# Cross attention loops: half blocks of keys between all score tiles, two turned rows in other PSUM banks, turns moved into attend; softmax copies first in L2a

## The chip, the cores and the metric

The kernel runs on one core of one Trainium2 chip. The metric is device time in microseconds (us) of one launch, measured over several runs; the median is what counts. A profile of one further execution, taken by the hardware profiler, gives the rows that are read below.

## The reference, cut to what matters

The reference is a residual network of four layers (L0 to L3), each with cross attention, self attention and a feed forward part, on x of 128 x 512 and a context of 2048 x 512, all in float32. The change touches three of its twelve parts:

```
# L2 cross attention (L3 is the same with an RMS norm of q and k in place of the rotation)
q = rope(layernorm(x) @ wq)        # 32 heads of 128
k = rope(ctx @ wk)                 # 8 heads of 128; each serves 4 query heads
v = ctx @ wv
p = softmax(q k^T / sqrt(128) + mask)       # 128 x 2048 for each head
x = x + (p v) @ wo
# L2 self attention: 32 heads of 16 over the 128 rows, causal, then @ wo.T
```

## The kernel before

The work is written by hand as one instruction stream for each engine; semaphores order the streams. `Phase` counts the events of a stretch by the name of their PSUM bank or buffer: `filled` and `drained` are waits for an event, and `room` waits until the bank's event before has been drained. An event list (`scores`, `project`, `turned`, `attend`) thus also says in which order a bank is used. There are eight PSUM banks of 128 x 512 float32; banks 0 to 3 are called `wide` in the profile, 4 to 7 `bank`.

`CrossAhead` runs L2x (`rope` true) and L3x. Both go over eight groups of one key head with its four query heads. The first group's projections stand ahead of the loop, seven turns of the loop follow, and the last group's softmax and output stand behind it. One turn g of the loop on TensorE (`group(g)` in `pe`) is, in order:

- score tiles (4, 5) to 15 of group g (`pe_tiles`, L2094): 128 keys by 512 columns (four heads of 128 queries) each, written in turn to banks 0 and 1. VectorE adds the mask to each (`dve_scores`, L2272), and takes a running maximum after each second one (L2283);
- between them, the projection of the keys of group g+1, in blocks of 512 keys: blocks 0 and 1 in halves (`pe_half_keys`), blocks 2 and 3 whole (`pe_keys`); all are recorded under line L246. In L2x two units of the values of L3x (`ahead3.pe`, L293) are computed here too;
- `mT`: the maximum is turned (four transposes, L239), VectorE reduces it (`dve_max`), and `mB` turns it back as a row for all partitions (`pe_max`, L1674). Both are in bank 6. ScalarE copies the row out (`act_max`, L2218). VectorE subtracts it from the scores in five pieces of 2, 2, 4, 4 and 4 tiles (`dve_shifts`, L2298), and ScalarE takes the exponential of each (`act_exps`, L2224);
- the queries of group g+1 (`pe_queries`, L246), also in bank 6;
- attend (`pe_attend`, L2123): for each of 16 key tiles four products of probabilities and values, into banks 2 and 3. After tiles 9, 11 and 13 the rotated or normed keys of g+1 are turned (`pe_keys_T`, L239);
- the fourth block of keys and the queries are turned, then the output of attend (`pe_heads_T`, bank 6), each copied out by ScalarE (L2213, L1820, L1848); then score tiles 0 to 3 of g+1, and the output projection (`pe_out`, L1736).

VectorE does the rotation of L2x in `keys(j)` (L1869 to L1873) or the norm of L3x (L1940), and the queries (L1920 at the end in L3x).

`L2Attn` (L2a) is the self attention in eight groups of four heads. On TensorE, turn g computes the scores of group g+1, turns the queries of g+2, computes one unit of the values of L3x (`ahead3.pe`, L293), turns the probabilities of g, and attends for g-1 (L2420). On ScalarE, turn g takes the exponential of g, copies the turned queries, copies the unit of values (L301) and starts its store (L304), and then copies the turned probabilities of g-1 (L2468).

Of the kernel before, what the change touches and what calls it, by code (L numbers as in the profile page):

```python
# [26 lines left out]
ACT = mybir.ActivationFunctionType  # L27
# [3 lines left out]
P = 128  # L31
# [4 lines left out]
GROUPS = 8  # L36
# [1957 lines left out]
class CrossAhead(CrossAttention):  # L1994
# [15 lines left out]
    def phases(self):  # L2010
        k = self.k
        scores = [("load_v", "load_v")] + [(f"s{t}", str(t % 2)) for t in range(KT)]
        scores += [("max", "key_max"), ("mT", "6"), ("mB", "6")]
        scores += [(f"shift{j}", "shift") for j in range(len(self.PIECES))]
        scores += [(f"exp{j}", "exp") for j in range(len(self.PIECES))]
        project = [("load_q", "load_q"), ("q", "6"), ("load_k", "load_k")] + [(f"k{b}", str(2 + b)) for b in self.BLOCKS]
        if not self.rope:
            project += [("q_sq", "q_squares"), ("q_var", "q_var"), ("q_rs", "q_rstd")]
            for b in self.BLOCKS:
                project += [(f"k_sq{b}", "k_squares"), (f"k_var{b}", "k_var"), (f"k_rs{b}", "k_rstd")]  # L2020
        turned = [(f"kT{b}", str(self.TURN_BANK[b])) for b in self.BLOCKS] + [("qT", "6")]
        attend = [("o0", "2"), ("o1", "3"), ("oT", "6"), ("load_wo", "load_wo")]
        self.first = self.p = Phase(k, [("load_mask", "load_mask"), ("load_tab", "load_rope"), ("ones", "ones_column"), ("a0", "6")]
                                    + ([] if self.rope else [("a1", "0"), ("a2", "1")]) + LN_EVENTS + project + turned)
        pair = [("a0", "0"), ("a1", "1")] if self.rope else []
        self.body = Phase(k, scores + pair + project + turned + attend + [("part", "part_done")], GROUPS - 1)
        tail = [(f"a{j}", str((4, 5)[j % 2])) for j in range(5)] if self.rope else []
        self.last = self.y = Phase(k, scores + tail + attend + [("y", "7")])
        if self.rope:
            self.ahead.host(self.first, "a0", [31])  # L2030
            k.ahead3.host(self.body, "a0", range(0, 14, 2))
            k.ahead3.host(self.body, "a1", range(1, 14, 2))
            for j in range(5):
                k.ahead3.host(self.last, f"a{j}", [14 + j])
        else:
            for j in range(3):
                self.ahead.host(self.first, f"a{j}", [29 + j])
# [67 lines left out]
    def pe_keys_T(self, pe, ph, b, g=0):  # L2105
# [2 lines left out]
        pe.wait_ge(*ph.room(f"kT{b}", g))  # L2108
        self.turn(pe, self.k.ps(self.TURN_BANK[b]), self.keys[:, 512 * b:512 * b + 512], 4).then_inc(ph.fill(f"kT{b}"), 1)

    def pe_attend(self, pe, ph, g=0, between=None):

        k = self.k
        pe.wait_ge(*ph.loaded("load_v", g))
        starts = {a: j for j, (a, b) in enumerate(self.PIECES)}
        for j in range(2):
            pe.wait_ge(*ph.room(f"o{j}", g))
        for t in range(KT):
            if t in starts:
                pe.wait_ge(*ph.done(f"exp{starts[t]}", g))  # L2120
            for h in range(PER_GROUP):
                c = t * 512 + h * P
                last = pe.matmul(k.ps(2 + h // 2)[:, h % 2 * (P + 1):(h % 2 + 1) * (P + 1)], self.probsT[:, c:c + P], self.values[:, t, :],  # L2123
                                 start=t == 0 and h % 2 == 0, stop=t == KT - 1 and h % 2 == 1, skip_group_check=True)
                if t == KT - 1 and h % 2 == 1:
                    last.then_inc(ph.fill(f"o{h // 2}"), 1)
            if between:
                between(t)

    def pe(self, pe):  # L2130
        k, f, b = self.k, self.first, self.body

        for u in (31,) if self.rope else (29, 30, 31):
            self.ahead.pe(pe, u)
        pe.wait_ge(*context_loaded(k))
        pe.wait_ge(*f.loaded("load_k"))
        for j in self.BLOCKS:
            self.pe_keys(pe, f, j)
            if j == 0:
                self.ln_pe(pe, f)  # L2140
        pe.wait_ge(*self.last.room("y"))
        pe.matmul(k.ps(7), k.zeros, k.xn, start=True, stop=False, skip_group_check=True)
        pe.wait_ge(*f.drained("ln"))
        self.pe_queries(pe, f)
        for j in self.BLOCKS:
            self.pe_keys_T(pe, f, j)
        self.pe_queries_T(pe, f)
        pe.wait_ge(*f.drained("qT"))
        self.pe_tiles(pe, b, range(0, 4))

        def group(g):
            self.pe_tiles(pe, b, (4, 5), g)
            pe.wait_ge(*b.loaded("load_k", g))
            self.pe_half_keys(pe, b, 0, 0, g)
            self.pe_half_keys(pe, b, 0, 1, g)
            self.pe_tiles(pe, b, (6, 7), g)
            self.pe_half_keys(pe, b, 1, 0, g)
            self.pe_tiles(pe, b, (8, 9), g)
            self.pe_half_keys(pe, b, 1, 1, g)
            self.pe_tiles(pe, b, range(10, 16), g)  # L2160
            self.pe_keys(pe, b, 2, g)
            if self.rope:
                k.ahead3.pe(pe, 2 * g)
            self.pe_max(pe, b, "mT", g)
            self.pe_keys(pe, b, 3, g)
            if self.rope:
                k.ahead3.pe(pe, 2 * g + 1)
            self.pe_max(pe, b, "mB", g)
            self.pe_queries(pe, b, g)

            def turns(t):
                if t in (9, 11, 13):
                    self.pe_keys_T(pe, b, (t - 9) // 2, g)

            self.pe_attend(pe, b, g, turns)
            self.pe_keys_T(pe, b, 3, g)
            self.pe_queries_T(pe, b, g)
            self.pe_heads_T(pe, b, g)

            pe.wait_ge(*b.drained("qT", g))  # L2180
            for j in self.BLOCKS:
                pe.wait_ge(*b.drained(f"kT{j}", g))
            self.pe_tiles(pe, b, range(0, 4), g + 1)
            self.pe_out(pe, b, g).then_inc(b.mark("part"), 1)

        if self.rope:
            for g in range(GROUPS - 1):
                group(g)
        else:
            with pe.Fori(0, GROUPS - 1) as g:  # L2190
                group(g)

        def units(*us):
            for u in us if self.rope else ():
                k.ahead3.pe(pe, u)

        self.pe_tiles(pe, self.last, range(4, 8))
        units(14)
        self.pe_tiles(pe, self.last, range(8, 12))
        units(15)  # L2200
        self.pe_tiles(pe, self.last, range(12, KT))
        units(16)
        self.pe_max(pe, self.last, "mT")
        units(17)
        self.pe_max(pe, self.last, "mB")
        units(18)
        self.pe_attend(pe, self.last)
        self.pe_heads_T(pe, self.last)
        self.pe_out(pe, self.last, stop=True).then_inc(self.last.fill("y"), 1)
# [5 lines left out]

    def act_max(self, act, ph, g=0):
        act.wait_ge(*ph.filled("mB", g))
        act.activation(self.mrow, self.k.ps(6), ACT.Copy).then_inc(ph.drain("mB"), 1)  # L2218

    def act_exps(self, act, ph, g=0, between=None):  # L2220
        for j, (a, b) in enumerate(self.PIECES):
# [78 lines left out]
    def dve(self, v):  # L2300
# [10 lines left out]
        with v.Fori(0, GROUPS - 1) as g:  # L2311
            keys = lambda j: self.dve_keys(v, b, j, g, False)
            if self.rope:
                k.chain.loop(g, 15)
                self.dve_scores(v, b, g)
                keys(0)
                self.dve_max(v, b, g)
                keys(1)
                self.dve_shifts(v, b, g)
                keys(2)  # L2320
                keys(3)
            else:
                k.chain.loop(g, 11)
                self.dve_scores(v, b, g, {11: lambda: self.dve_keys_var(v, b, 0, g), 13: lambda: self.dve_keys_var(v, b, 1, g)})
                self.dve_max(v, b, g)
                keys(0)
                keys(1)
                self.dve_keys_var(v, b, 2, g)
                self.dve_shifts(v, b, g, (0, 1, 2))
                keys(2)  # L2330
                self.dve_shifts(v, b, g, (3, 4))
                self.dve_keys_var(v, b, 3, g)
                keys(3)
# [12 lines left out]
class L2Attn(Layer):  # L2346
# [97 lines left out]
    def act(self, act):  # L2444
# [13 lines left out]
        for g in range(GROUPS + 1):  # L2458
# [2 lines left out]
                act.activation(self.probs[g % 2], self.probs[g % 2], ACT.Exp).then_inc(p.mark(f"exp{g}"), 1)  # L2461
            if g + 2 < GROUPS:
                queries_T(g + 2)
            if g < GROUPS:
                k.ahead3.act(act, 20 + g)
            if g >= 1:
                act.wait_ge(*p.filled(f"pT{g - 1}"))
                act.activation(self.pT[(g - 1) % 2], k.ps(2 + (g - 1) % 2), ACT.Copy).then_inc(p.drain(f"pT{g - 1}"), 1)  # L2468

    def rotate(self, v, src, out, tmp, n):  # L2470
        both = lambda ap: ap.rearrange("p (h s n) -> p h s n", s=2, n=8)
# [496 lines left out]
```

## Time and profile before

| | us |
|---|---|
| median of 3 runs | 1828.69 (1821.83 to 1829.45) |
| the profiled execution, its own time | 1826.9 |
| its span, from the first to the last instruction | 1825.0 |
| TensorE (PE) busy in the span | 1690.8 (93%) |
| VectorE (DVE) busy | 993.3 (54%) |
| ScalarE (ACT) busy | 446.2 (24%) |
| one turn of the L2x loop, tiles 0 to 3 to tiles 0 to 3 | 63.8 |
| one turn of the L3x loop | 57.0 |

The mean granted TensorE clock of the execution is 0.982 of full speed. A PE busy time counts each matmul from its start to its modelled end, and these overlap; so the distance from one start to the next says what a matmul costs.

### The profile page before, as it was taken

The page shows a single profiled execution, that of the slowest core. Times are in us where ns is not written, and L with a number is a line of the kernel's source. Part 1 is how long each engine was busy: PE and PEld are TensorE (multiplying, and loading weights), DVE is VectorE, ACT ScalarE, POOL GpSimd, SP SyncE. Part 2 cuts the span into 40 slices and gives each one's busy share as a digit, 9 for nine tenths or more (in the row PEclk, how much of TensorE's full clock was granted, in tenths as well). Part 3 has the DMA queues.
Part 4 walks back from the last instruction along what each step waited for, and adds up shares of the span by engine and source line. Part 5 has one row for each costly group of instructions (what it writes and reads, how often), then busy time and mean ns, then how long its engine had stood idle before and what let it go on. Part 6 is the DMA issues. An engine that isn't in the chain of part 4 may idle for free.

```text
span 1825.0 us, 22053 instructions
## 1 busy us (share of the span) xinstructions
PE 1690.8 (93%) x8466; PEld 1117.9 (61%) x8466; DVE 993.3 (54%) x1693; ACT 446.2 (24%) x892; POOL 60.0 (3%) x75
## 2 busy tenths in 40 slices
PE   6999889999999999999999999888999999999977
PEld 3455444566776467667767765554657777677754
DVE  2234322278888356665756665332266566665664
ACT  1411112153434102112202211321123333133310
POOL 0000000000000000000000000000010010000100
PEclk9999999999999999999999999989999999999988
DMA  8154630156774342112112214330212211122034
GB/s 333 64 179 167 229 129 1 64 226 239 278 282 178 145 150 64 64 47 87 41 61 73 64 35 138 131 136 24 87 35 70 75 52 52 52 69 75 23 161 158
DMA packets 70056, 206.90 MB, mean 113 GB/s; under 512 B 4072, under 2 KB 53608, under 8 KB 54000
## 3 DMA queue, kind: packets, MB, share of 16 engines
q1 hardware_dynamic: 31984, 187.20, 28.3%
q10 hardware_dynamic: 38016, 18.88, 3.5%
q8 instruction: 44, 0.72, 0.2%
q14 instruction: 12, 0.10, 0.0%
HBM read 188.96 MB, written 17.10 MB: 113 GB/s over the span
## 4 chain that ended last, share of the span: by engine, by line
PE 83%; DVE 9%; ACT 4%; issue 2%; DMA 1%; ACTq 1%; POOL 0%; DVEq 0%; POOLq 0%; SPq 0%
PE bank L246 14%; PE wide L246 13%; PE wide L2123 12%; PE wide L2094 10%; PE bank L293 8%; PE wide L293 4%; PE wide L1123 3%; PE bank L1175 3%; PE bank L1736 3%; PE bank L239 3%; DVE mem L2272 2%; DVE mem L2283 2%; PE bank L1155 1%; PE bank L583 1%; PE wide L239 1%
## 5 line engine op out<-in xcount | busy, mean ns | idle before, releaser
L246 PE MATMUL bank<-mem 128*128 128x128 f32 (+2 forms) x1448 | 299.7, 363 | 26.6 <-ACT mem L2218 14.5
L246 PEld LDWEIGHTS bank<-mem 128*128 128x128 f32 x1448 | 195.4, 194 | 120.7 <-issue 103.5
L2094 PE MATMUL wide<-mem 128*128 128x512 f32 x512 | 246.6, 609 | 18.2 <-DVE mem L2272 16.7
L2272 DVE TENSOR_TENSOR mem<-wide,mem 128x512 f32<-128x512 f32 x256 | 174.9, 690 | 155.7 <-PE wide L2094 152.5
L246 PE MATMUL wide<-mem 128*128 128x128 f32 (+2 forms) x1360 | 256.4, 343 | 2.3 <-ACT mem L234 1.7
L2123 PE MATMUL wide<-mem 128*128 128x129 f32 x2048 | 241.2, 277 | 3.6 <-ACT mem L2224 3.6
L2123 PEld LDWEIGHTS wide<-mem 128*128 128x128 f32 x2048 | 237.0, 194 | 11.7 <-issue 11.3
L246 PEld LDWEIGHTS wide<-mem 128*128 128x128 f32 x1360 | 183.8, 192 | 82.7 <-issue 77.7
L2298 DVE TENSOR_TENSOR mem<-mem 128x2048 f32<-128x2048 f32 (+1 forms) x80 | 144.0, 1859 | 66.6 <-ACT mem L2218 66.6
L2094 PEld LDWEIGHTS wide<-mem 128*128 128x128 f32 x512 | 86.3, 191 | 134.1 <-DVE mem L2272 84.4
L293 PE MATMUL bank<-mem 128*128 128x512 f32 x344 | 164.1, 624 | 3.6 <-issue 3.6
L2224 ACT ACTIVATE mem<-mem 128x2048 f32<-128x2048 f32 (+1 forms) x80 | 125.6, 1570 | 46.9 <-DVE mem L2298 45.2
L2283 DVE TENSOR_TENSOR mem<-mem 128x1024 f32<-128x1024 f32 x96 | 117.6, 1225 | 3.3
L293 PEld LDWEIGHTS bank<-mem 128*128 128x128 f32 x344 | 67.5, 202 | 83.3 <-issue 82.9
L239 PE MATMUL bank<-mem 128*128 128x128 f32 x464 | 71.0, 280 | 40.7 <-ACT mem L1820 12.2
L239 PEld LDWEIGHTS bank<-mem 128*128 128x128 f32 x464 | 53.6, 142 | 71.0 <-issue 37.9
L301 ACT ACTIVATE mem<-wide 128x512 f32<-128x512 f32 x21 | 12.5, 597 | 310.6 <-PE wide L293 307.4
L293 PE MATMUL wide<-mem 128*128 128x512 f32 x168 | 75.3, 593 | 0.0
L1123 PE MATMUL wide<-mem 128*128 128x128 f32 x640 | 74.4, 279 | 0.0
L1123 PEld LDWEIGHTS wide<-mem 128*128 128x128 f32 x640 | 73.7, 196 | 0.0
L1295 DVE SCALAR_TENSOR_TENSOR mem<-mem 128x128 f32<-128x128 f32 x240 | 69.3, 347 | 2.0
L301 ACT ACTIVATE mem<-bank 128x512 f32<-128x512 f32 x43 | 25.6, 596 | 176.0 <-PE bank L293 166.6
(289 smaller groups left out, 1481.1 us busy)
## 6 DMA issues: line engine op xcount, KB each, us to landing
mem<-in_l1a SPq DMA_DIRECT2D x16, 2048.0 KB, 7.5
mem<-in_l1a SPq DMA_DIRECT2D x8, 2560.0 KB, 8.6
mem<-in_l2x SPq DMA_DIRECT2D x16, 1024.0 KB, 5.0
mem<-in_l3x SPq DMA_DIRECT2D x16, 1024.0 KB, 4.9
mem<-in_l0a SPq DMA_DIRECT2D x8, 1536.0 KB, 6.4
mem<-in_l0a SPq DMA_DIRECT2D x8, 1024.0 KB, 5.0
l2x_values<-mem ACTq DMA_DIRECT2D x32, 256.0 KB, 2.3
mem<-scan_cs SPq DMA_DIRECT2D x8, 1024.0 KB, 6.8
```

The lines of the kernel that those rows point to most:

```text
L239: last = pe.transpose(out[:, j * P:(j + 1) * P], src[:, j * P:(j + 1) * P], self.k.ident)
L246: last = pe.matmul(out[:, 0:n], src[:, o, :], w[:, o, :], start=start and o == 0, stop=stop and o == DC - 1)
L293: last = pe.matmul(out, k.ctxT[:, o, t * P:(t + 1) * P], self.wv[:, o, :], start=o == 0, stop=o == DC - 1)
L1123: last = pe.matmul(out[:, j * P:(j + 1) * P], self.wx[:, o, t * P:(t + 1) * P], k.xnT[:, o, :], start=o == 0, stop=o == DC - 1)
L1175: last = pe.matmul(k.ps(7), self.yT[:, t * P:(t + 1) * P], self.wout[:, t, :], start=False, stop=stop and t == XT - 1, skip_group_check=True)
L1295: last = v.scalar_tensor_tensor(out=out, in0=src, scalar=w(t, 3 - j), in1=out, op0=ALU.mult, op1=ALU.add)
L2094: pe.matmul(self.k.ps(t % 2), self.keysT[:, t * P:(t + 1) * P], self.qT, start=True, stop=True).then_inc(ph.fill(f"s{t}"), 1)
L2123: last = pe.matmul(k.ps(2 + h // 2)[:, h % 2 * (P + 1):(h % 2 + 1) * (P + 1)], self.probsT[:, c:c + P], self.values[:, t, :], start=t == 0 ...
L2224: act.activation(block, block, ACT.Exp).then_inc(ph.mark(f"exp{j}"), 1)
L2272: v.tensor_tensor(heads(tile(t), PER_GROUP), heads(k.ps(t % 2), PER_GROUP), every_head(self.mask[:, t * P:(t + 1) * P], PER_GROUP), ALU.ad ...
L2283: k.link(v.tensor_tensor(pair, tile(0, 2) if t == 3 else pair, tile(t - 1, 2), ALU.max))
L2298: v.tensor_tensor(block, block, every_head(self.mrow, b - a), ALU.subtract).then_inc(ph.mark(f"shift{j}"), 1)
```

## The change

In `CrossAhead`, for both loops:

- the four halves of key blocks 0 and 1 stand one each after tiles (4, 5), (6, 7), (8, 9) and (10, 11), so that tiles 12 to 15 alone run without a half behind each pair; before, the two halves of block 0 stood together after (4, 5), and tiles 10 to 15 ran without;
- `mB`, the maximum as a row, is in bank 0, and the turned output of attend in bank 4; both were in bank 6. So the queries' projection in bank 6 now follows on `mT` in that bank and no longer on `mB`;
- inside attend, the keys' turns stand after tiles 9, 10, 11 and 13 and the queries' turn after tile 14; behind attend come tiles 0 and 1, the turn of the output, and tiles 2 and 3;
- in L2x VectorE rotates block 2 of the keys ahead of the five subtractions, not behind them.

In L2a, ScalarE copies the turned probabilities of g-1 ahead of the unit of values of turn g.

```diff
@@ -2010,22 +2010,23 @@
     def phases(self):
         k = self.k
         scores = [("load_v", "load_v")] + [(f"s{t}", str(t % 2)) for t in range(KT)]
-        scores += [("max", "key_max"), ("mT", "6"), ("mB", "6")]
+        scores += [("max", "key_max"), ("mT", "6")]
         scores += [(f"shift{j}", "shift") for j in range(len(self.PIECES))]
         scores += [(f"exp{j}", "exp") for j in range(len(self.PIECES))]
+        row = [("mB", "0")]
         project = [("load_q", "load_q"), ("q", "6"), ("load_k", "load_k")] + [(f"k{b}", str(2 + b)) for b in self.BLOCKS]
         if not self.rope:
             project += [("q_sq", "q_squares"), ("q_var", "q_var"), ("q_rs", "q_rstd")]
             for b in self.BLOCKS:
                 project += [(f"k_sq{b}", "k_squares"), (f"k_var{b}", "k_var"), (f"k_rs{b}", "k_rstd")]
         turned = [(f"kT{b}", str(self.TURN_BANK[b])) for b in self.BLOCKS] + [("qT", "6")]
-        attend = [("o0", "2"), ("o1", "3"), ("oT", "6"), ("load_wo", "load_wo")]
+        attend = [("o0", "2"), ("o1", "3"), ("oT", "4"), ("load_wo", "load_wo")]
         self.first = self.p = Phase(k, [("load_mask", "load_mask"), ("load_tab", "load_rope"), ("ones", "ones_column"), ("a0", "6")]
                                     + ([] if self.rope else [("a1", "0"), ("a2", "1")]) + LN_EVENTS + project + turned)
         pair = [("a0", "0"), ("a1", "1")] if self.rope else []
-        self.body = Phase(k, scores + pair + project + turned + attend + [("part", "part_done")], GROUPS - 1)
+        self.body = Phase(k, scores + pair + row + project + turned + attend + [("part", "part_done")], GROUPS - 1)
         tail = [(f"a{j}", str((4, 5)[j % 2])) for j in range(5)] if self.rope else []
-        self.last = self.y = Phase(k, scores + tail + attend + [("y", "7")])
+        self.last = self.y = Phase(k, scores + row + tail + attend + [("y", "7")])
         if self.rope:
             self.ahead.host(self.first, "a0", [31])
             k.ahead3.host(self.body, "a0", range(0, 14, 2))
@@ -2108,6 +2109,30 @@
         pe.wait_ge(*ph.room(f"kT{b}", g))
         self.turn(pe, self.k.ps(self.TURN_BANK[b]), self.keys[:, 512 * b:512 * b + 512], 4).then_inc(ph.fill(f"kT{b}"), 1)
 
+    def pe_queries_T(self, pe, ph, g=0):
+        pe.wait_ge(*ph.drained("q", g))
+        super().pe_queries_T(pe, ph, g)
+
+    def pe_max(self, pe, ph, name, g=0):
+        if name == "mT":
+            return super().pe_max(pe, ph, name, g)
+        k = self.k
+        pe.wait_ge(*ph.drained("mT", g))
+        pe.wait_ge(*ph.room("mB", g))
+        for h in range(PER_GROUP):
+            last = pe.transpose(k.ps(0)[:, h * P:(h + 1) * P], self.m[:, h:h + 1].broadcast_to([P, P]), k.ident)
+        last.then_inc(ph.fill("mB"), 1)
+
+    def pe_heads_T(self, pe, ph, g=0):
+        pe.wait_ge(*ph.drained("o0", g))
+        pe.wait_ge(*ph.drained("o1", g))
+        pe.wait_ge(*ph.room("oT", g))
+        self.turn(pe, self.k.ps(4), self.on, PER_GROUP).then_inc(ph.fill("oT"), 1)
+
+    def act_heads_T(self, act, ph, g=0):
+        act.wait_ge(*ph.filled("oT", g))
+        act.activation(self.oT, self.k.ps(4), ACT.Copy).then_inc(ph.drain("oT"), 1)
+
     def pe_attend(self, pe, ph, g=0, between=None):
 
         k = self.k
@@ -2151,13 +2176,10 @@
         def group(g):
             self.pe_tiles(pe, b, (4, 5), g)
             pe.wait_ge(*b.loaded("load_k", g))
-            self.pe_half_keys(pe, b, 0, 0, g)
-            self.pe_half_keys(pe, b, 0, 1, g)
-            self.pe_tiles(pe, b, (6, 7), g)
-            self.pe_half_keys(pe, b, 1, 0, g)
-            self.pe_tiles(pe, b, (8, 9), g)
-            self.pe_half_keys(pe, b, 1, 1, g)
-            self.pe_tiles(pe, b, range(10, 16), g)
+            for j in range(4):
+                self.pe_half_keys(pe, b, j // 2, j % 2, g)
+                self.pe_tiles(pe, b, (6 + 2 * j, 7 + 2 * j), g)
+            self.pe_tiles(pe, b, (14, 15), g)
             self.pe_keys(pe, b, 2, g)
             if self.rope:
                 k.ahead3.pe(pe, 2 * g)
@@ -2169,18 +2191,21 @@
             self.pe_queries(pe, b, g)
 
             def turns(t):
-                if t in (9, 11, 13):
-                    self.pe_keys_T(pe, b, (t - 9) // 2, g)
+                if t in (9, 10, 11):
+                    self.pe_keys_T(pe, b, t - 9, g)
+                if t == 13:
+                    self.pe_keys_T(pe, b, 3, g)
+                if t == 14:
+                    self.pe_queries_T(pe, b, g)
 
             self.pe_attend(pe, b, g, turns)
-            self.pe_keys_T(pe, b, 3, g)
-            self.pe_queries_T(pe, b, g)
-            self.pe_heads_T(pe, b, g)
 
             pe.wait_ge(*b.drained("qT", g))
             for j in self.BLOCKS:
                 pe.wait_ge(*b.drained(f"kT{j}", g))
-            self.pe_tiles(pe, b, range(0, 4), g + 1)
+            self.pe_tiles(pe, b, (0, 1), g + 1)
+            self.pe_heads_T(pe, b, g)
+            self.pe_tiles(pe, b, (2, 3), g + 1)
             self.pe_out(pe, b, g).then_inc(b.mark("part"), 1)
 
         if self.rope:
@@ -2215,7 +2240,7 @@
 
     def act_max(self, act, ph, g=0):
         act.wait_ge(*ph.filled("mB", g))
-        act.activation(self.mrow, self.k.ps(6), ACT.Copy).then_inc(ph.drain("mB"), 1)
+        act.activation(self.mrow, self.k.ps(0), ACT.Copy).then_inc(ph.drain("mB"), 1)
 
     def act_exps(self, act, ph, g=0, between=None):
         for j, (a, b) in enumerate(self.PIECES):
@@ -2316,8 +2341,8 @@
                 keys(0)
                 self.dve_max(v, b, g)
                 keys(1)
+                keys(2)
                 self.dve_shifts(v, b, g)
-                keys(2)
                 keys(3)
             else:
                 k.chain.loop(g, 11)
@@ -2461,11 +2486,11 @@
                 act.activation(self.probs[g % 2], self.probs[g % 2], ACT.Exp).then_inc(p.mark(f"exp{g}"), 1)
             if g + 2 < GROUPS:
                 queries_T(g + 2)
-            if g < GROUPS:
-                k.ahead3.act(act, 20 + g)
             if g >= 1:
                 act.wait_ge(*p.filled(f"pT{g - 1}"))
                 act.activation(self.pT[(g - 1) % 2], k.ps(2 + (g - 1) % 2), ACT.Copy).then_inc(p.drain(f"pT{g - 1}"), 1)
+            if g < GROUPS:
+                k.ahead3.act(act, 20 + g)
 
     def rotate(self, v, src, out, tmp, n):
         both = lambda ap: ap.rearrange("p (h s n) -> p h s n", s=2, n=8)
```

## Rows read from the trace of the kernel before

**Rows 1.** The page: chain that ended last, costliest groups (busy, mean ns).

```profile
PE 83%; DVE 9%; ACT 4%; issue 2%; DMA 1%; ACTq 1%; POOL 0%; DVEq 0%; POOLq 0%; SPq 0%
...
L2272 DVE TENSOR_TENSOR mem<-wide,mem 128x512 f32<-128x512 f32 x256 | 174.9, 690 | 155.7 <-PE wide L2094 152.5
...
L2283 DVE TENSOR_TENSOR mem<-mem 128x1024 f32<-128x1024 f32 x96 | 117.6, 1225 | 3.3
```

**Rows 2.** Windows: length, busy PE, PEld, DVE, ACT, POOL, granted clock, DMA, GB/s.

```profile
788.00:852.00 64.00, 60.84 (x355) 43.92 (x354) 41.42 (x60) 13.16 (x15) 0.00 (x0) 1.00 0.20 63
...
1200.00:1212.00 12.00, 10.01 (x34) 5.90 (x32) 2.67 (x4) 2.73 (x6) 0.00 (x0) 0.72 0.07 22
```

**Rows 3.** Timeline, PE, scores of one L2x turn: start, us, what, [idle before].

```profile
803.82 1.88 PE L2094 MATMUL wide<-mem 128*128 128x512 f32 x4
...
805.53 1.95 PE L246 MATMUL wide<-mem 128*128 128x128 f32 x16
...
807.32 3.79 PE L2094 MATMUL wide<-mem 128*128 128x512 f32 x8
...
812.06 1.98 PE L2094 MATMUL wide<-mem 128*128 128x512 f32 x4 [0.95 <-DVE mem L2272]
...
813.88 3.73 PE L246 MATMUL bank<-mem 128*128 128x128 f32 x32
```

**Rows 4.** Timeline, row of the maximum to attend, same L2x turn.

```profile
828.33 0.60 PE L1674 MATMUL bank<-mem 128*128 128x128 f32 x4
...
830.20 8.97 DVE L2298 TENSOR_TENSOR mem<-mem 128x1024 f32<-128x1024 f32 x5 [5.94 <-ACT mem L2218]
...
830.31 3.67 PE L246 MATMUL bank<-mem 128*128 128x512 f32 x8 [1.38 <-ACT mem L2218]
...
833.82 9.10 PE L2123 MATMUL wide<-mem 128*128 128x129 f32 x80
...
834.79 1.91 ACT L2224 ACTIVATE mem<-mem 128x2048 f32<-128x2048 f32 x1 [1.14 <-DVE mem L2298]
```

**Rows 5.** Timeline, end of attend to output projection, the L2x turn before.

```profile
785.63 1.04 PE L239 MATMUL bank<-mem 128*128 128x128 f32 x8
...
786.12 0.42 DVE L1949 TENSOR_TENSOR mem<-wide,mem 128x256 f32<-128x256 f32 x1
...
787.50 0.63 PE L239 MATMUL bank<-mem 128*128 128x128 f32 x4 [0.83 <-ACT mem L1820]
...
787.96 3.79 PE L2094 MATMUL wide<-mem 128*128 128x512 f32 x8
...
791.59 3.60 PE L1736 MATMUL bank<-mem 128*128 128x512 f32 x8
```

**Rows 6.** Timeline, the same three places in one L3x turn.

```profile
1442.09 1.04 PE L239 MATMUL bank<-mem 128*128 128x128 f32 x8
...
1448.26 3.60 PE L1736 MATMUL bank<-mem 128*128 128x512 f32 x8
...
1463.99 3.79 PE L2094 MATMUL wide<-mem 128*128 128x512 f32 x8
...
1478.67 0.60 PE L1674 MATMUL bank<-mem 128*128 128x128 f32 x4
...
1483.50 9.10 PE L2123 MATMUL wide<-mem 128*128 128x129 f32 x80
...
1484.53 1.91 ACT L2224 ACTIVATE mem<-mem 128x2048 f32<-128x2048 f32 x1 [0.24 <-DVE mem L2298]
...
1496.40 0.69 DVE L1920 TENSOR_TENSOR mem<-bank,mem 128x512 f32<-128x512 f32 x1 [1.12 <-POOL mem L1623]
```

**Rows 7.** Lines by form, PE, loop of L2a: busy, mean ns, idle before.

```profile
L2420 PE MATMUL bank<-mem 128*128 128x16 f32 x64 | 8.3, 265 | 9.0 <-ACT mem L2468 9.0
```

**Rows 8.** Timeline, loop of L2a: two units of values.

```profile
1205.27 5.59 PE L293 MATMUL bank<-mem 128*128 128x512 f32 x8
...
1215.11 3.60 PE L293 MATMUL bank<-mem 128*128 128x512 f32 x8
```

## The prediction

> **What bounds the kernel now.** I read the chain that ended last first: PE carries 83% of it [rows 1]. So in most stretches time falls only where PE waits less. Next the windows over the two loops: in an L2x turn, shown for seven of each loop, PE is busy all but a few us and the granted clock is 1.00 [rows 2]; nothing is to be had from the matmuls themselves. What is left are pauses of PE within a turn, so the timeline of one turn comes last, read from start to start of PE's groups, because busy times include modelled ends. Turns repeat to within 0.1 us, so one turn of each loop is worked out and taken seven times.
>
> The unit prices come from there. Two score tiles cost 805.53 - 803.82 = 1.71 us, a half block of keys 807.32 - 805.53 = 1.79, a block 3.58 [rows 3]. Four transposes cost 787.96 - 787.50 = 0.46 [rows 5]. Attend goes through 80 matmuls in 9.10, four key tiles (32) in 3.6 [rows 4].
>
> Three pauses stand in an L2x turn. Tiles 10 to 15 have no half block behind each pair; VectorE needs 0.69 + 0.69 + 1.23 = 2.61 us for a pair [rows 1], PE 1.71, and PE waits [rows 3]. The queries wait for ScalarE's copy of the row of the maximum, since both use bank 6 [rows 4]. Behind attend the output's turn waits for the copy of the turned queries, in bank 6 again [rows 5]. L3x has the same three [rows 6]. In L2a PE waits 9.0 us, in seven waits, for ScalarE's copy of the turned probabilities [rows 7], which is queued behind the copy of a unit of values and the issue of its store.
>
> **The halves between the score tiles.** No matmul is added. From tile 10 to block 2 took 813.88 - 807.32 = 6.56 us [rows 3]. With a half behind each pair up to tile 11, PE needs 1.71 + 1.79 = 3.50 for what takes VectorE 2.61, so VectorE has nothing left over when tile 12 comes. Tiles 12 to 15 then go as tiles 0 to 3 do now, which also meet a VectorE without arrears: 791.59 - 787.96 = 3.63 [rows 5]. The half taken out between (8, 9) and (10, 11) stands elsewhere at the same price. New distance, tiles 10 and 11 included: 1.71 + 3.63 = 5.34; gain 1.22. What is late next is the maximum: after its add of tile 13 VectorE has 1.23 + 5 x 0.69 = 4.7 us of work, PE a tile and block 2, 0.86 + 3.58 = 4.4. In L2x a unit of values stands in between and covers this. In L3x nothing does: from tile 10 to the row took 1478.67 - 1463.99 = 14.68 [rows 6]; the new sum is 5.34 + two blocks 7.16 + a turn 0.46 + a wait that I put at 0.5 = 13.46; gain 1.22 too. Bounds: nothing, if VectorE's arrears only move, to 1.4.
>
> **The row in bank 0.** The queries no longer wait for it; bank 6 is free since the reduction, a block earlier, and bank 0 since tile 14 or the unit of values before it. From the row to attend took 833.82 - 828.33 = 5.49; its work is 0.46 + 3.51 = 3.97, so 1.52 could go. But the row itself comes no earlier, nor the exponentials behind it. The third piece, needed at key tile 4, ends at 834.79 + 1.91 = 836.70 [rows 4]; attend, begun 1.52 earlier, would ask for it at 835.9. It now reaches tile 4 at 833.82 + 3.6 = 837.4, so only about 0.65 of the 1.52 is kept. L3x: 1483.50 - 1478.67 = 4.83, of which 0.86 is pause; the third piece ends at 1486.44, attend would ask at 1486.24 and asks now at 1487.1; gain 0.6 [rows 6]. Bounds: 0, and the whole pause. The rotation of block 2 ahead of the subtractions costs nothing: VectorE stands idle 5.94 us there, until the row is copied [rows 4]. If that cover were gone, the subtractions would be late by the block's rotation. It also ends VectorE's keys earlier.
>
> **The turns inside attend and the end of the turn.** The turns cost the same wherever they stand. From the end of attend to the output projection took 791.59 - 785.63 = 5.96 [rows 5]; the work in it is three turns, 1.38, and four tiles, 3.43, together 4.81. Now the queries' copy has key tile 15 (0.9 us) above it, about what turn's end and copy need. The output's turn needs VectorE's 786.12 + 0.42 = 786.54, 0.91 behind attend's end; tiles 0 and 1 (1.71) cover that, and its copy runs under tiles 2 and 3. VectorE, free at 0.91, adds tile 0 before tile 2 wants its bank. I leave 0.1 of wait: gain 1.05. In L3x 1448.26 - 1442.09 = 6.17 gives 1.26 [rows 6]. There the normed queries are the tightest point: VectorE ends them at 1496.40 + 0.69 = 1497.09; in the new order PE wants them after attend's tile 14. Tile 4 starts at about 1486.5; eleven tiles of 0.9 and four turns later it is 1498.2. The slack is 1.1 us. Bounds: 0 to 1.15 and 1.36.
>
> **L2a.** PE's attend finds the probabilities already copied; the unit's copy and store, now behind, have the next scores and queries as cover. Six of the seven waits go; in the last group the copy still follows the last unit, and part stays. I take 8.7 of the 9.0 [rows 7], bounds 8 and 10 (ends are modelled).
>
> Of eight units of values in that loop three took 5.3 to 5.6 us, as the first shown, the others about 3.6; the three together cost 5.4 more [rows 8]. The granted clock of that stretch is 0.72, so part of it ran at 1.2 GHz, the rest at 2.4 [rows 2]. Whether fewer pauses bring these back, the trace of before can't show: bounds 0 and 5.4. The loops, with pauses shorter than a tenth, hold 1.00, while L2a keeps its small matmuls; I take 3. The Trainium skill (TensorE: Matmul & The Clock Gate, What's actually happening) has the low level as the default and activity as what lifts it; by that alone all 5.4 would return and the sum would come out 2.4 lower, at about 1770. The trace agrees so far as the busy loop is at 1.00 and the pausing one is not.
>
> **The sum.** L2x 1.22 + 0.65 + 1.05 = 2.92, seven times 20.4. L3x 1.22 + 0.6 + 1.26 = 3.08, seven times 21.6. L2a 8.7, clock 3. Together 53.7. The profiled execution took 1826.9 and lies 1.8 below the median of 1828.69; 1826.9 - 53.7 = 1773.2. I forecast 1773.
>
> **The rivals.** *All pauses close* as worked out: 1773, its own range 1768 to 1779, chance 0.66.
>
> *The exponentials set attend.* Their chain (row, copy, subtraction, exponential) is the shortest cover here. If the copy comes later by 0.65, nothing of the second gain is left: 7 x (0.65 + 0.6) = 8.8, 1782. For it: it already eats more than half of the L2x pause. Against: nothing is put ahead of it on ScalarE. Chance 0.14.
>
> *It does better.* The clock of L2a returns in full (2.4) and attend starts partly earlier than the third piece suggests (up to 7.9): 1763 to 1768, chance 0.10.
>
> *The pauses only move.* VectorE's adds, or one of the new waits inside attend, hold PE by as much as before: with L2a alone 1826.9 - 11.7 = 1815, without 1827. Against: slacks of about 1 us at each place. Chance 0.05, 0.03 of it without a difference.
>
> *Slower: the clock falls in the loops.* The groups of matmuls become more and shorter, in more banks. One unit at the low level costs 5.59 - 3.60 = 2.0 us [rows 8]. One such fall in each of the 14 turns costs 28: 1801. The gain without clock, 50.7, is gone at 25 falls, nearly two in each turn; three in each give 1776.2 + 84 = 1860. Against: the loops hold 1.00 today with three pauses a turn [rows 2], and the change takes pauses away. Chance 0.05, 0.02 of it past the point of no gain, 0.01 near it. The Trainium skill (same page, A second HAM failure mode: psum-queue depth-cycling) tells of a kernel whose clock swings because PE pauses briefly between groups while it cycles through banks; that rule speaks against this change, and the loops' 1.00 against its reach here.
>
> About 0.5% (9 us) is what a measurement of this kernel can tell from no change. Faster by more: 0.66 + 0.14 + 0.10 + 0.02 + 0.02 = 0.94; within: 0.03 + 0.01 = 0.04; slower 0.02. The range, 1764 to 1786, takes in the likeliest case, nearly all of the second and third, and leaves out about 0.12.
>
> **What the profile after would show.** Right: tile 12 to block 2 in about 3.6 us; queries right behind the row, with a new wait of attend at key tile 4 for the exponential, 0.9 us in L2x and 0.25 in L3x; tiles 0 and 1 straight behind attend; turns of 60.9 and 54.0 us; no wait of PE for L2468 but the last. Wrong: a wait of the turns at tile 13 or 14 for VectorE in L3x, score tiles 2 and 3 held by VectorE's adds, or a clock under 1.00 in the loops.

## The result, and the profile after

The changed kernel takes 1775.11 us (median of four runs, 1773.89 to 1778.26), against 1829.07 before in the same comparison: ratio 0.971, interval 0.9694 to 0.9726. The forecast was 1773, within 1764 to 1786. In a later comparison on one chip the same kernel took 1772.06 (0.9696, 0.9676 to 0.9717). The profiled execution took 1774.3 us, its span is 1772.5. So the sum of 53.7 us stands against 1826.9 - 1774.3 = 52.6. Two of its terms were off by five us each, in opposite directions, so that the total is closer than its parts.

The windows of the changed kernel, in the columns of [rows 2], show one turn of the L2x loop, all but 0.7 us of one of the L3x loop, and two stretches of the loop of L2a:

```profile
785.00:846.00 61.00, 60.41 (x353) 43.98 (x352) 41.62 (x61) 13.22 (x14) 0.00 (x0) 1.00 0.22 67
1405.00:1459.00 54.00, 52.97 (x336) 40.91 (x335) 35.67 (x46) 17.44 (x45) 5.04 (x5) 1.00 0.20 63
...
1174.00:1186.00 12.00, 12.00 (x62) 7.84 (x60) 5.17 (x8) 4.58 (x8) 0.00 (x0) 1.00 0.35 122
1186.00:1213.00 27.00, 27.00 (x127) 16.74 (x127) 11.70 (x18) 9.07 (x16) 0.00 (x0) 1.00 0.16 45
```

PE is busy 60.4 of 61 us in the L2x loop, but 53.0 of 54 in that of L3x: a pause is left there. In L2a PE is busy throughout, and its clock is 1.00 where it was 0.72 [rows 2].

The timeline of one L2x turn after, PE's groups and one exponential, answers to [rows 3 to 5]:

```profile
780.75 1.94 PE L2095 MATMUL wide<-mem 128*128 128x512 f32 x4
...
782.53 0.60 PE L239 MATMUL bank<-mem 128*128 128x128 f32 x4
...
782.96 1.88 PE L2095 MATMUL wide<-mem 128*128 128x512 f32 x4
...
784.68 3.60 PE L1736 MATMUL bank<-mem 128*128 128x512 f32 x8
...
802.13 3.79 PE L2095 MATMUL wide<-mem 128*128 128x512 f32 x8
...
805.75 3.73 PE L246 MATMUL bank<-mem 128*128 128x128 f32 x32
...
820.21 0.60 PE L2123 MATMUL wide<-mem 128*128 128x128 f32 x4
...
820.64 3.60 PE L246 MATMUL bank<-mem 128*128 128x512 f32 x8
...
824.54 3.81 PE L2148 MATMUL wide<-mem 128*128 128x129 f32 x32 [0.29 <-ACT mem L2249]
826.67 1.91 ACT L2249 ACTIVATE mem<-mem 128x2048 f32<-128x2048 f32 x1 [1.14 <-DVE mem L2323]
828.64 5.62 PE L2148 MATMUL wide<-mem 128*128 128x129 f32 x48 [0.29 <-ACT mem L2249]
```

Tiles 12 to 15 take 805.75 - 802.13 = 3.62 us, the queries follow the row by 0.43, and attend now waits for exponentials, at its first tile and at its fifth. From tile 0 to the output projection it is 784.68 - 780.75 = 3.93. The whole turn is 60.9 us.

The same places in one L3x turn, with two instructions of VectorE, the add of tile 13 and the last maximum, [rows 6]:

```profile
1427.31 0.69 DVE L2297 TENSOR_TENSOR mem<-wide,mem 128x512 f32<-128x512 f32 x1 [0.17 <-PE wide L2095]
...
1429.01 3.73 PE L246 MATMUL bank<-mem 128*128 128x128 f32 x32
...
1432.39 0.69 DVE L2301 TENSOR_TENSOR mem<-mem 128x512 f32<-128x512 f32 x1
...
1433.22 0.65 PE L239 MATMUL bank<-mem 128*128 128x128 f32 x4 [0.47 <-DVE mem L2301]
...
1437.28 0.60 PE L2123 MATMUL wide<-mem 128*128 128x128 f32 x4
...
1441.15 3.73 PE L2148 MATMUL wide<-mem 128*128 128x129 f32 x32
...
1445.11 5.63 PE L2148 MATMUL wide<-mem 128*128 128x129 f32 x48 [0.22 <-ACT mem L2249]
...
1457.23 1.06 PE L2148 MATMUL wide<-mem 128*128 128x129 f32 x8
1457.43 0.69 ACT L1820 ACTIVATE mem<-bank,mem 128x512 f32<-128x512 f32 x1 [0.64 <-PE bank L239]
...
1458.63 1.98 PE L2095 MATMUL wide<-mem 128*128 128x512 f32 x4 [0.35 <-issue]
```

Here the maximum's turn waits 1433.22 - 1429.01 - 3.58 = 0.63 us for VectorE, and tile 0 starts 0.51 us after the queries' copy has ended at 1458.12, though nothing in the trace is still to come. The second is new and was not forecast. The turn is 54.66 us, 0.7 more than forecast.

### The profile page after: what moved, and what is told of

It reads as the page before. It is cut to its first block, busy times and chain, and to the rows that moved or that the text cites. A ratio compares the mean times of both kernels' runs of the same rounds, so it can differ in the third digit from the quotient of the medians.

```text
span 1772.5 us, 22246 instructions
## 1 busy us (share of the span) xinstructions
PE 1677.7 (95%) x8466; PEld 1117.8 (63%) x8466; DVE 995.3 (56%) x1693; ACT 447.1 (25%) x892; POOL 60.4 (3%) x75
## 4 chain that ended last, share of the span: by engine, by line
PE 81%; DVE 10%; ACT 4%; issue 3%; ACTq 1%; POOL 0%; DMA 0%; DVEq 0%; SPq 0%; POOLq 0%
PE wide L246 13%; PE wide L2095 12%; PE bank L246 12%; PE wide L2148 10%; PE bank L293 8%; PE wide L293 4%; PE wide L1123 4%; PE bank L1175 3%; PE bank L1736 3%; DVE mem L2323 3%; PE bank L239 3%; ACT mem L2249 2%; PE bank L583 1%; PE bank L1155 1%; PE wide L239 1%
## 5 line engine op out<-in xcount | busy, mean ns | idle before, releaser
L246 PE MATMUL wide<-mem 128*128 128x128 f32 (+2 forms) x1360 | 260.2, 344 | 2.3 <-ACT mem L234 1.7
L2148 PE MATMUL wide<-mem 128*128 128x129 f32 x2048 | 249.6, 277 | 9.2 <-ACT mem L2249 9.2
L293 PE MATMUL bank<-mem 128*128 128x512 f32 x344 | 159.5, 609 | 3.9 <-issue 3.9
L1123 PE MATMUL wide<-mem 128*128 128x128 f32 x640 | 74.4, 279 | 0.0
```

The costliest lines, as they stand in the source:

```text
L246: last = pe.matmul(out[:, 0:n], src[:, o, :], w[:, o, :], start=start and o == 0, stop=stop and o == DC - 1)
L293: last = pe.matmul(out, k.ctxT[:, o, t * P:(t + 1) * P], self.wv[:, o, :], start=o == 0, stop=o == DC - 1)
L1123: last = pe.matmul(out[:, j * P:(j + 1) * P], self.wx[:, o, t * P:(t + 1) * P], k.xnT[:, o, :], start=o == 0, stop=o == DC - 1)
```

## The experiments

For e1 to e4 and e9, theory A is the prediction's account: each pause had its own cause, and the numbers of one turn times seven. For the runs that go after what was left, it is the account given ahead of the run. Theory B is named for each run. The first four undo one part each. Their times are medians of four runs; 1775.11 and 1772.06 are two measurements of the changed kernel, so differences of 3 us from run to run are to be allowed for, and the turns of the loops, which repeat to 0.1 us, are the sharper reading.

**e1_l2a_back.** The order on ScalarE in L2a:

```diff
+            if g < GROUPS:
+                k.ahead3.act(act, 20 + g)
             if g >= 1:
                 act.wait_ge(*p.filled(f"pT{g - 1}"))
...
-            if g < GROUPS:
-                k.ahead3.act(act, 20 + g)
```

> The changed kernel (1775.1 us) with one thing undone: in L2a ScalarE copies the unit of values ahead of the turned probabilities again. Theory A (the pauses and the low clock are one thing: without the pauses the units of values keep their 3.6 us): seven waits of PE return, 9 to 10 us, and with them some units of over 5 us, up to 5.4; 1786 to 1791. Theory B (the clock of this stretch came back by chance of the execution, and only the waits are due to the order): 9 to 10 us more, units of values still at 3.6 us; 1784 to 1785.

Measured: 1791.95 us. In the timeline of PE the waits are back, and with them units of values at the low clock:

```profile
1187.31 5.79 PE L293 MATMUL bank<-mem 128*128 128x512 f32 x8
...
1194.83 1.06 PE L2445 MATMUL bank<-mem 128*128 128x16 f32 x8 [1.29 <-ACT mem L2493]
...
1205.19 5.29 PE L293 MATMUL bank<-mem 128*128 128x512 f32 x8
```

Three units of the loop behind its first take 5.3 to 5.8 us, as in the kernel before; two of them are shown. The time lies 1 us above theory A's range, and L2a takes 86.61 us to its output projection again. Theory A: the pauses and the low clock go and come together. Theory B, waits alone, ends at 1785.

**e2_row_bank6.** The row of the maximum:

```diff
-        scores += [("max", "key_max"), ("mT", "6")]
+        scores += [("max", "key_max"), ("mT", "6"), ("mB", "6")]
...
-        row = [("mB", "0")]
+        row = []
...
-            last = pe.transpose(k.ps(0)[:, h * P:(h + 1) * P], ...
+            last = pe.transpose(k.ps(6)[:, h * P:(h + 1) * P], ...
...
-        act.activation(self.mrow, self.k.ps(0), ACT.Copy)...
+        act.activation(self.mrow, self.k.ps(6), ACT.Copy)...
```

> The changed kernel with one thing undone: the row of the maximum is in bank 6 again, so the queries wait for its copy. Theory A (the exponential of the third piece takes over as what attend waits for, so only 0.65 us of the pause in L2x and 0.6 in L3x was ever to be had): 7 x 1.25 = 8.8 us more, 1784; PE's wait for the exponential at key tile 4 disappears. Theory B (the whole pause was gained, 1.5 and 0.86): 16.7 more, 1792.

Measured: 1782.58 us; turns 61.4 in L2x and 55.1 in L3x, 0.5 more each. In L3x the queries wait again, and attend runs without a wait at tile 4:

```profile
1389.17 3.70 PE L246 MATMUL bank<-mem 128*128 128x512 f32 x8 [0.69 <-ACT mem L2243]
1392.71 9.10 PE L2148 MATMUL wide<-mem 128*128 128x129 f32 x80
```

Theory A: the exponentials kept the rest of this pause.

**e3_halves_back.** The seven lines of the old order of halves and tiles in place of the loop over j.

```diff
-            for j in range(4):
-                self.pe_half_keys(pe, b, j // 2, j % 2, g)
-                self.pe_tiles(pe, b, (6 + 2 * j, 7 + 2 * j), g)
-            self.pe_tiles(pe, b, (14, 15), g)
+            self.pe_half_keys(pe, b, 0, 0, g)
+            self.pe_half_keys(pe, b, 0, 1, g)
...
+            self.pe_tiles(pe, b, range(10, 16), g)
```

> The changed kernel with one thing undone: the halves of key blocks 0 and 1 stand as before, two after tiles 4 and 5, none after 10 to 15. Theory A: tile 10 to block 2 grows by 1.2 us in each turn of both loops, and in L3x 0.15 is given back at the turn of the maximum: 16 us more, 1791. Theory B (VectorE's arrears only moved to the turn of the maximum in L3x, where PE now waits 0.6): L2x alone loses, 8.5 us, 1783.6.

Measured: 1789.8 us; turns 62.1 and 55.8, so 1.2 and 1.1 more. In L3x the wait within the tiles is back, and that for the maximum is down to 0.2:

```profile
1439.02 1.99 PE L2095 MATMUL wide<-mem 128*128 128x512 f32 x4 [1.07 <-DVE mem L2300]
...
1444.78 0.66 PE L239 MATMUL bank<-mem 128*128 128x128 f32 x4 [0.20 <-DVE mem L2304]
```

Theory A, with the small part that moves to the maximum.

**e4_end_back.** The order behind attend as before, the banks as after.

```diff
-                if t in (9, 10, 11):
-                    self.pe_keys_T(pe, b, t - 9, g)
-                if t == 13:
-                    self.pe_keys_T(pe, b, 3, g)
-                if t == 14:
-                    self.pe_queries_T(pe, b, g)
+                if t in (9, 11, 13):
+                    self.pe_keys_T(pe, b, (t - 9) // 2, g)
...
+            self.pe_keys_T(pe, b, 3, g)
+            self.pe_queries_T(pe, b, g)
+            self.pe_heads_T(pe, b, g)
...
-            self.pe_tiles(pe, b, (0, 1), g + 1)
-            self.pe_heads_T(pe, b, g)
-            self.pe_tiles(pe, b, (2, 3), g + 1)
+            self.pe_tiles(pe, b, range(0, 4), g + 1)
```

> The changed kernel with the order behind attend undone but the banks kept: turns of the keys after tiles 9, 11, 13, then block 3, the queries and the output (still in bank 4), then tiles 0 to 3. Theory A (moving the queries' turn ahead of key tile 15 matters, since its copy on ScalarE otherwise has only the output's turn above it): tiles start 1.9 us behind attend's end in place of 0.9 with the two turns counted in, about 0.75 more a turn in both loops, 10.5 in all, 1785.6. Theory B (the shared bank 6 alone made the pause): no change, 1775.

Measured: 1783.38 us; turns 61.6 and 55.5, 0.7 and 0.8 more. All three turns now run in one go, and the tiles wait:

```profile
1408.44 1.70 PE L239 MATMUL bank<-mem 128*128 128x128 f32 x12
1410.90 3.89 PE L2095 MATMUL wide<-mem 128*128 128x512 f32 x8 [0.76 <-ACT mem L2134]
```

Theory A: with the banks alone a third of the gain forecast for the end in L2x would have come (1.05 less 0.7), and next to none of what L3x gained there.

**e9_dve_back.** The one edit costed at nothing:

```diff
-                keys(2)
                 self.dve_shifts(v, b, g)
+                keys(2)
                 keys(3)
```

> The changed kernel with VectorE's order of L2x undone: block 2 of the keys is rotated behind the five subtractions again. Theory A (it stands in idle time either way, and the turn of block 2 inside attend comes late enough): turns of 60.9 us as in the changed kernel, 1775. Theory B (the rotation behind the subtractions is what the turns after tiles 11, 13 and 14 would wait for, so this edit was needed for the new order): block 2 ends 2.2 us later, some tenths of wait in each L2x turn, 1777 to 1780.

Measured: 1772.71 us, beside 1772.06 for the changed kernel on the same chip; L2x turns 60.9. No difference: theory A.

**e13_after_again.** The changed kernel, unedited.

> The changed kernel again, unedited, beside the two above on one chip: 1775, L2x turns of 60.9 and L3x turns of 54.7 us, and all units of values in the loop of L2a under 3.7 us if the return of the clock there is no chance of one execution; over 5 us for some of them if it is.

Measured: 1772.06 us, turns 60.9 and 54.65, and the seven units of values behind the first one of the loop of L2a at 3.4 to 3.6 us in the chain. So they stood in every kernel here that has the new order, eleven profiles in all, with a granted clock of 1.00 over 39 us from the second unit on; in the two of the old order, before and e1, three of the seven did not. The first unit, behind PE's long idle time at the start of L2a, took 4.8 to 5.8 us in all thirteen; the prediction had left it out of its count of slow ones, and out of its sum.

The other four kernels go after what was left.

**e5_waits.** PE's waits ahead of tile 0:

```diff
-            pe.wait_ge(*b.drained("qT", g))
             for j in self.BLOCKS:
                 pe.wait_ge(*b.drained(f"kT{j}", g))
+            pe.wait_ge(*b.drained("qT", g))
```

> The changed kernel with PE's waits ahead of tile 0 of the next group in another order: first for the four blocks of turned keys, long copied, then for the turned queries, copied last. Theory A (in L3x, where the loop's waits are against a register's value, PE works off the four waits only after the copy of the queries, and that is the pause of 0.5 us between the copy and tile 0 that I had not forecast): 0.3 to 0.4 in each of seven turns of L3x, 2 to 3 us less than 1775, 1772.5; L2x, with constants, unchanged. Theory B (the pause lies in the copy or in the loop itself): no change in the pause, 1775.

Measured: 1770.44 us. In L3x the turn is 54.28, 0.38 less, and tile 0 follows attend with 0.14 between:

```profile
1455.77 1.06 PE L2148 MATMUL wide<-mem 128*128 128x129 f32 x8
1456.80 1.98 PE L2095 MATMUL wide<-mem 128*128 128x512 f32 x4
```

(Eight matmuls of attend take 0.89 from start to start: 1456.80 - 1455.77 - 0.89 = 0.14.) Theory A for L3x. But the L2x turn became 61.07, 0.17 longer, which neither theory expected. Together the turns give 7 x 0.21 = 1.5 us; the rest of the difference lies within what the runs differ by.

**e6_copy_first.** ScalarE's copy of the row:

```diff
-                k.ahead3.act(act, 2 * g + 1)
             for j in (0, 1, 2):
                 self.act_squares(act, b, j, g)
             self.act_max(act, b, g)
+            if self.rope:
+                k.ahead3.act(act, 2 * g + 1)
```

> The changed kernel with ScalarE's copy of the row of the maximum ahead of the second unit of values in the turn of L2x. Theory A (the exponentials' chain is what attend waits for, 0.46 at its first tile and 0.53 at the fifth, and it begins 0.6 late behind the unit's copy and the issue of its store): L2x turns 0.6 shorter, 4.3 us less, 1771. Theory B (attend waits for something else too, or the unit's copy, now later, holds up the exponentials in turn): no gain, 1775.

Measured: 1770.57 us; L2x turns 60.3, 0.6 less; L3x unchanged at 54.65. Theory A.

**e7_halves_later.** Each half a pair of tiles later:

```diff
-            self.pe_tiles(pe, b, (4, 5), g)
+            self.pe_tiles(pe, b, range(4, 8), g)
...
-                self.pe_tiles(pe, b, (6 + 2 * j, 7 + 2 * j), g)
-            self.pe_tiles(pe, b, (14, 15), g)
+                self.pe_tiles(pe, b, (8 + 2 * j, 9 + 2 * j), g)
...
-                ... 13: lambda: self.dve_keys_var(v, b, 1, g)
+                ... 15: lambda: self.dve_keys_var(v, b, 1, g)
```

> The changed kernel with each half block one pair of tiles later: none between (4, 5) and (6, 7), one each behind (6, 7) to (12, 13); in L3x the sums of squares of block 1 are finished after tile 15 in place of 13. Theory A (PE's wait for the maximum in L3x, 0.63, is VectorE's work on the last four tiles, which then has 1.8 us more above it): the wait is gone, L3x turns 0.6 shorter, L2x unchanged, 4.4 us less, 1770.7. Theory B (VectorE needs the same time whatever stands between, and the wait moves to the row): no gain, 1775.

Measured: 1771.02 us; L3x turns 53.97, 0.7 less, L2x 60.9. The maximum's turn comes without a wait, 3.57 after block 2:

```profile
1431.99 3.73 PE L246 MATMUL bank<-mem 128*128 128x128 f32 x32
1435.56 0.60 PE L239 MATMUL bank<-mem 128*128 128x128 f32 x4
```

Theory A.

**e10_pieces.** The third piece in two:

```diff
-    PIECES = [(0, 2), (2, 4), (4, 8), (8, 12), (12, 16)]
+    PIECES = [(0, 2), (2, 4), (4, 6), (6, 8), (8, 12), (12, 16)]
...
```

> The changed kernel with the third piece of subtraction and exponential, key tiles 4 to 7, in two pieces of two tiles. Theory A (attend waits at key tile 4 because that piece is long): PE's wait there, 0.53 in L2x and 0.39 in L3x, goes, and no later piece is late: 6 us less, 1769. Theory B (the starts of the two added instructions make the pieces behind them late, and PE waits at tile 6 or 8 in place of 4): no gain, 1775.

Measured: 1766.51 us; turns 60.3 in L2x and 54.2 in L3x, 0.55 and 0.5 less. In L3x attend runs to tile 9 in one go (80 matmuls from 1435.84, as 1392.71 above). Theory A; the turns give 7.4 of the 8.6 us.

**e12_best.** All four edits, the waits in L3x only.

```diff
...
-            pe.wait_ge(*b.drained("qT", g))
+            if self.rope:
+                pe.wait_ge(*b.drained("qT", g))
             for j in self.BLOCKS:
                 pe.wait_ge(*b.drained(f"kT{j}", g))
+            if not self.rope:
+                pe.wait_ge(*b.drained("qT", g))
...
```

> Four edits on the changed kernel together: the waits for the turned keys ahead of that for the queries in L3x alone, ScalarE's copy of the row first in L2x, the halves one pair later, the third piece in two. Theory A (they take away different waits, but for the first copy and the pieces in L2x, which share one of 1.0 us): L3x turns 54.66 - 0.38 - 0.69 - 0.49 = 53.1, L2x turns 60.9 - 1.0 = 59.9; 7 x 2.56 = 17.9 less than 1775.1, 1757. Theory B (with those gone the next wait of the exponentials or of VectorE's queries takes half of it): 1766.

Measured: 1755.23 us (1755.0 to 1758.79, five runs), ratio to the kernel before 0.9613 (0.96 to 0.9627); the changed kernel beside it took 1772.06. Turns are 59.8 and 53.1 us. The timeline of PE in one turn of L2x and one of L3x:

```profile
820.23 3.60 PE L246 MATMUL bank<-mem 128*128 128x512 f32 x8
823.66 9.10 PE L2148 MATMUL wide<-mem 128*128 128x129 f32 x80
...
1364.39 3.73 PE L246 MATMUL bank<-mem 128*128 128x128 f32 x32
1367.96 0.60 PE L239 MATMUL bank<-mem 128*128 128x128 f32 x4
...
1391.43 1.06 PE L2148 MATMUL wide<-mem 128*128 128x129 f32 x8
1392.47 1.98 PE L2095 MATMUL wide<-mem 128*128 128x512 f32 x4
```

Attend follows the queries at once and runs to tile 9 without a wait; the wait for the maximum is gone; 0.15 is left ahead of tile 0. Theory A, to 2 us.

## Why the prediction was right, and which terms were off

The forecast's turns and sums against the profiles of before and after:

| stage | forecast gain, us | measured, us | where the measured is from |
|---|---|---|---|
| L2x, seven turns | 20.4 | 20.2 | 7 x (63.79 - 60.90) |
| L3x, seven turns | 21.6 | 16.5 | 7 x (57.02 - 54.66) |
| L2a, to its output projection | 11.7 | 16.9 | 86.56 - 69.67, chain, from the end of L2x's output projection |
| behind L2a, to the first tile of L3x | 0 | -3.4 | 74.44 - 77.81, chain |
| the rest | 0 | 2.4 | 52.6 less the four above |

That the total came out within 1.1 us is luck: L3x fell 5.1 short, L2a gave 5.2 more, 3.4 were lost behind L2a, and 2.4 came elsewhere, where it was not traced. What the terms stand for is shown by the first four runs: by the lengths of L2a and of the turns, e1 gives back 16.9 us, e2 7, e3 16 and e4 10.5, about 50 of the 52.6.

- **The halves.** Forecast 1.22 in both loops. e3 lost 1.2 and 1.1. Tiles 12 to 15 took 3.62 where 3.63 was taken from tiles 0 to 3: the same pattern elsewhere in the trace was a good price. The wait for the maximum in L3x was put at 0.5 and is 0.63: from the add of tile 13 to the last maximum VectorE takes 1433.08 - 1428.00 = 5.1 us, not 4.7, since the gaps between its instructions and a small one of the norm (L1926) were not counted; e7 removed the wait by work of PE above it.
- **The row in bank 0.** Forecast 0.65 and 0.6 of a pause of 1.52 and 0.86. e2 lost 0.5 in each. The wait of attend at tile 4 was forecast and is there. e10 and e6 show the chain behind it from two sides: a shorter third piece and an earlier copy each give 0.6 in L2x. That the queries' pause was not the price of the edit is the main point of the prediction, and it held.
- **The end of the turn.** In L2x from attend to tile 0 no time is lost, as forecast. In L3x the term of 1.26 was mis-sized: 0.1 was left for waits, and 0.5 came, between the end of the queries' copy and tile 0. Of the 0.7 that the L3x turn is too long, this is the largest part. e5 showed that 0.38 of it goes when the waits for the long copied keys come first: tile 0 is then 0.14 behind the copy. That PE works off the waits behind the one that holds it only after that one fits this, but L2x speaks against a plain rule. There tile 0 comes 0.09 behind the copy with the open wait first, and 0.25 (779.26 - 778.41 - 0.60) in e5 with the open wait last. The L2x turns are written out one after the other and wait for constants, while L3x is a hardware loop that waits for values of a register; that the registers make the waits dear there is argued from this difference and was not tried by itself. Why the other order costs L2x 0.17 stays open.
- **L2a.** The mechanism was right and its size too small by 5.2. Six of the seven waits went; the last stayed with 0.5, as the lines of PE in the loop after show, which answer to [rows 7]:

```profile
L293 PE MATMUL bank<-mem 128*128 128x512 f32 x56 | 25.4, 596 | 0.0
L2445 PE MATMUL bank<-mem 128*128 128x16 f32 x64 | 7.8, 254 | 0.5 <-ACT mem L2491 0.5
```

  Two terms were mis-sized. The waits gave up more than their modelled 1.29, as a turn of the probabilities and the attend behind it show, two lines before the change and two after:

```profile
1199.57 0.60 PE L239 MATMUL wide<-mem 128*128 128x128 f32 x4
1201.46 1.06 PE L2420 MATMUL bank<-mem 128*128 128x16 f32 x8 [1.29 <-ACT mem L2468]
...
1183.83 0.60 PE L239 MATMUL wide<-mem 128*128 128x128 f32 x4
1184.26 0.96 PE L2445 MATMUL bank<-mem 128*128 128x16 f32 x8
```

  From start to start it is 1.89 before and 0.43 after, and attend itself is 0.1 shorter: 1.56 at six places and 0.9 at the last, together 10.2 where 8.7 was forecast and 10 was the bound. The larger part is the clock, forecast at 3 of 5.4: no unit of values behind the first was slow any more, mean 596 ns of a matmul where [rows 8] show 5.59 us for eight. With the 5.4 came 1.3 of small matmuls ahead of the slow unit shown there (1205.27 - 1202.46 = 2.81 us, now 1.52), which no term had; 10.2 + 5.4 + 1.3 = 16.9. The prediction set beside its 3 that by the Trainium skill (TensorE: Matmul & The Clock Gate, What's actually happening) activity lifts the low clock, and all 5.4 would return; the trace agrees. It is also the first half of the rival *It does better*, whose second half did not come.
- **What no term had.** Behind L2a the profiled execution lost 3.4 us: the output projection of L2a, ahead of which PE idles as before, and the first projections of the feed forward part ran at the low clock for longer. In the chains of the kernel before, of the profiled execution after and of the repeat (e13), from the output projection of L2x to the first tile of L3x:

```profile
1167.33 3.70 PE bank L1736 x8
...
1257.59 5.11 PE bank L246 x8
...
1268.92 13.84 PE wide L246 x32
...
1332.03 7.50 PE wide L2094 x12
```

```profile
1145.29 3.70 PE bank L1736 x8
...
1218.66 6.72 PE bank L246 x8
...
1231.61 15.53 PE wide L246 x32
...
1296.47 7.47 PE wide L2095 x12
```

```profile
1219.70 5.22 PE bank L246 x8
...
1231.13 13.84 PE wide L246 x32
```

  The repeat has 5.22 and 13.84, as the kernel before has 5.11 and 13.84. Of the eleven profiles of the new order, after and e5 take 77.8 and 77.7 us from the output projection of L2a to the first tile of L3x, the other nine 74.5 to 74.8, and the kernel before 74.4. So it comes and goes from execution to execution and is not the change's doing. The spans of the two profiled executions, 1772.5 and 1770.4, differ by 2.1 us; what makes up the 3 us between the two medians was not shown.
- **The slower rival.** The clock in the loops of L2x and L3x stayed at 1.00 in every profile, with groups shorter and in more banks. The rule that spoke against the change (the Trainium skill, same page, A second HAM failure mode: psum-queue depth-cycling) finds no support in these loops; a swing of that kind, short pauses and a clock that falls and rises, was in L2a (0.72 from 1200 to 1212 us, 1.00 to 1222, 0.79 to 1238), and there the change took it away.

## What to carry to other kernels

Where one engine is busy nearly all of a loop (60.84 of 64 us here [rows 2]), read its timeline from start to start and ask of each pause what ends next if this one is closed: the pause at the queries was 1.5 us, and the exponentials behind it let only 0.5 go. The order of several waits ahead of one matmul is worth a trial in each loop: in L3x the waits for what was long done cost 0.38 us less ahead of the open one, in L2x the same order cost 0.17 more. On the engine that feeds the critical one, put the copy that is waited for ahead of the copy that is not: that gave 16.9 us in L2a and, done again in L2x (e6), 0.6 in each of seven turns, 4.2.

## What the runs showed of the hardware that was not expected

Short waits of 1.29 us between small matmuls went with a clock of 0.72 over 12 us of L2a [rows 2], and with 6.7 us lost besides the waits themselves (16.9 - 10.2); with the waits gone the same matmuls ran at 1.00 in all eleven profiles of the new order. Whether fewer or shorter waits would have been harmless was not tried. In the loop of L3x, a row of waits of which only the first was still open put the next matmul 0.51 us behind the event, and 0.14 with the open one last; in L2x the same two orders gave 0.09 and 0.25.
